# Attention sweep: order of VectorE's operations within a step, and when logits are loaded

## What was changed

In each step VectorE now does: AND, its own sides of the next step, at most one operation of putting together, and then the mask (before: AND, mask, sides, putting together). Putting together is spread over seven steps (3 to 9) instead of four (5 to 8), the sums are taken after the sides of step 1 instead of 2, and the number of sides that VectorE has in a step comes from a function of the run. The numbers in a run are then 48 (run 0), 47 (odd runs), 44 (even runs from 2 to 14) and 64 (run 15), where they were 46, and 64 in runs 14 and 15. `left` is loaded in eight pieces of 128 KB, one a step from step 4, each behind the adjacency chunk of its step.

```diff
in attention_layer (ScalarE, at value block FIRST_LEFT), the first load:
-                            act.dma_start(left[:, 0, :, :], left_t[0:HP, 0:WB].partition_broadcast(P)
-                                          ).then_inc(left_in[0], 16)
+                            n = WB // LEFT_PARTS
+                            for hh in range(HP):
+                                for part in range(LEFT_PARTS):
+                                    cols = slice(part * n, (part + 1) * n)
+                                    act.dma_start(left[:, 0, hh, cols], left_t[hh, cols].partition_broadcast(P)
+                                                  ).then_inc(left_in[0][hh], 16)
...
-def sides_on_vector(k, last_window):
-    both = last_window or k in BOTH_STEPS
-    return tuple(hh * ST + ST - 1 for hh in range(HP)) if both else ((HP - 1) * ST + ST - 1,)
-BOTH_STEPS = (1, 3, 5, 7, 10, 12, 14, 17, 19, 21, 23, 26, 28, 30)
+def sides_on_vector(run, k):
+    if run == RUNS_WITHOUT_MASKS:
+        return 2
+    if run > 0 and k <= TAKE_AT + 2:
+        return (1, 3, 2, 2)[k]
+    if run > 0 and k - 1 in SUM_AT:
+        return 1
+    if run >= PAIRS and run % PAIRS == 0 and k - 1 in ROWS_AT:
+        return 1
+    return 1 + k % 2
-TAKE_AT = 2
-SUM_AT = (5, 6, 7, 8)
-ROWS_AT = (9, 13, 18)
-TANH_AT, SQUARE_AT = 11, 16
+LEFT_FROM, LEFT_PARTS = 4, 4
+RUNS_WITHOUT_MASKS = 15
+TAKE_AT = 1
+SUM_AT = (3, 4, 5, 6, 7, 8, 9)
+ROWS_AT = (10, 14, 18)
+TANH_AT, SQUARE_AT = 12, 16
...
+        def own_sides(run, k):
+            return tuple(range(HP * ST - sides_on_vector(run, k), HP * ST))
+        def left_landed(engine, run, hh):
+            engine.wait_ge(left_in[run % 2][hh], 16 * LEFT_PARTS * (run // 2 + 1))
...
 SyncE:
-                def load_left(run):
+                def load_left(run, hh, part):
...
                 for run, w, pair, k, step in steps():
-                    if k == 0 and run + 1 < RUNS:
-                        load_left(run + 1)
                     T = MASKS_BEFORE + step + ADJ_RING - 1
                     if T < masks.total:
                         masks.load(sp, T)
+                    if LEFT_FROM <= k < LEFT_FROM + HP * LEFT_PARTS and run + 1 < RUNS:
+                        load_left(run + 1, *divmod(k - LEFT_FROM, LEFT_PARTS))
...
 ScalarE, in a step (the waits of the takes now stand ahead of the sides, the takes behind them as before):
+                    takes = list(range(WT)) if run > 0 and k == TAKE_AT else []
+                    if takes:
+                        may_take(run - 1)
...
 VectorE, the loop:
                                             ALU.bitwise_and).then_inc(sel_ready, 1)
-                    if MASKS_BEFORE + step < masks.total:
-                        masks.make(dve, MASKS_BEFORE + step, masks.place(mask, MASKS_BEFORE + step).squeeze(1), ident[:, :])
                     if step + 1 < TOTAL:
                         work_out_sides((step + 1) // STEPS, (step + 1) % STEPS, step + 1)
                     if run > 0 and k in SUM_AT:
                         put_together(run - 1, SUM_AT.index(k))
                     if w > 0 and pair == 0 and k in ROWS_AT:
                         attended(w - 1, ROWS_AT.index(k))
+                    if MASKS_BEFORE + step < masks.total:
+                        masks.make(dve, MASKS_BEFORE + step, masks.place(mask, MASKS_BEFORE + step).squeeze(1), ident[:, :])
```

More of the change, by code:

```diff
@@ L157, in attention_layer @@
         left = k.sb("left", [P, 2, HP, WB])
-        left_in = [k.sem(f"left_in{u}") for u in range(2)]
+        left_in = [[k.sem(f"left_in{u}_{hh}") for hh in range(HP)] for u in range(2)]
         masks = Masks(nc, k, adj_w, NT)
@@ L541, in attention_sweep @@
         sel = s.sb("sel", [P, SEL_RING, HP, ST, WB], U8)
-        neg_right = s.sb("neg_right", [P, STEPS, H])
+        neg_right = s.sb("neg_right", [P, NT, H])
         sums = s.sb("sums", [P, WT, COLS])
@@ L593, in load_left @@
                     pair, w = run % PAIRS, run // PAIRS
-                    rows = left_t[pair * HP:(pair + 1) * HP, w * WB:(w + 1) * WB]
-                    sp.dma_start(left[:, run % 2, :, :], rows.partition_broadcast(P)).then_inc(left_in[run % 2], 16)
+                    n = WB // LEFT_PARTS
+                    row = left_t[pair * HP + hh, w * WB + part * n:w * WB + (part + 1) * n]
+                    sp.dma_start(left[:, run % 2, hh, part * n:(part + 1) * n], row.partition_broadcast(P)
+                                 ).then_inc(left_in[run % 2][hh], 16)
                 def store_rows(w):
@@ L615, in _, with take_block, may_take @@
             def _(act):
-                def take_sums(run):
+                def take_block(run, t):
+                    act.wait_ge(block_done, run * WT + t + 1)
+                    nc.scalar.activation(sums[:, t, :], ps[:, t, 0:COLS], ACT.Copy).then_inc(taken, 1)
+                def may_take(run):
                     if run > 0:
@@ L621, in take_sums @@
                         act.wait_ge(reduced, run // PAIRS)
-                    for t in range(WT):
-                        act.wait_ge(block_done, run * WT + t + 1)
-                        nc.scalar.activation(sums[:, t, :], ps[:, t, 0:COLS], ACT.Copy).then_inc(taken, 1)
                 def take_tanh(w):
@@ L637, in _ @@
                         act.wait_ge(sel_ready, step - SIDE_RING + 1)
[L638 to L645, removed]
+                    mine = [j for j in range(HP * ST) if j not in own_sides(run, k)]
+                    takes = list(range(WT)) if run > 0 and k == TAKE_AT else []
+                    if takes:
+                        may_take(run - 1)
+                    for j in mine:
+                        hh, t = j // ST, k * ST + j % ST
+                        h = pair * HP + hh
+                        if k == 0 and j % ST == 0:
+                            left_landed(act, run, hh)
+                        op = nc.scalar.activation(side[:, step % SIDE_RING, hh, j % ST, :], left[:, run % 2, hh, :],
+                                                  ACT.Sign, bias=right[:, t, h:h + 1])
                     op.then_inc(side_act, 1)
-                    if run > 0 and k == TAKE_AT:
-                        take_sums(run - 1)
+                    for t in takes:
+                        take_block(run - 1, t)
                     if w > 0 and pair == 0 and k == TANH_AT:
@@ L652, in _ @@
                         take_squares(w - 1)
-                take_sums(RUNS - 1)
+                may_take(RUNS - 1)
+                for t in range(WT):
+                    take_block(RUNS - 1, t)
                 take_tanh(NW - 1)
@@ L660, in _ @@
                 sel32 = sel[:, :, :, :, :].rearrange("p u h t i -> p u h (t i)").bitcast(UINT32)
-                own_sides = 0
+                sides_made = 0
                 OPS = 6
@@ L665, in put_together @@
                     w, pair = run // PAIRS, run % PAIRS
-                    link = Chain(dve, chain_dve, run * OPS + (0, 1, 4, 6)[stage])
+                    link = Chain(dve, chain_dve, run * OPS + min(stage, OPS))
                     heads = slice(pair * HP, (pair + 1) * HP)
@@ L676, in put_together @@
                         link(nc.vector.tensor_tensor(above, above, by_head[:, :, :, 1, 0, :], ALU.subtract))
+                    if stage == 2:
                         link(nc.vector.tensor_tensor(above, above, rows[0], ALU.mult))
+                    if stage == 3:
                         link(nc.vector.tensor_tensor(below, below, rows[1], ALU.mult))
-                    if stage == 2:
+                    if stage == 4:
                         link(nc.vector.tensor_tensor(above, above, below, ALU.add))
+                    if stage == 5:
                         link(nc.vector.reciprocal(rec[:, :, :], above[:, :, :, D]))
-                    if stage == 3:
+                    if stage == 6:
                         if pair == 0 and w > 0:
@@ L705, in attended @@
                                                 ALU.add).then_inc(reduced, 1)
-                nc.vector.tensor_scalar(neg_right[:, :, :], right[:, ST - 1::ST, :], -1.0, None, ALU.mult).then_inc(setup, 1)
+                nc.vector.tensor_scalar(neg_right[:, :, :], right[:, :, :], -1.0, None, ALU.mult).then_inc(setup, 1)
                 dve.wait_ge(setup, 1)
                 def work_out_sides(run, k, step):
[L711 to L715, removed]
+                    nonlocal sides_made
+                    seen = set()
+                    for j in own_sides(run, k):
+                        hh, t = j // ST, k * ST + j % ST
                         h = run % PAIRS * HP + hh
+                        if k == 0 and hh not in seen:
+                            left_landed(dve, run, hh)
+                            seen.add(hh)
                         nc.vector.tensor_scalar(side[:, step % SIDE_RING, hh, j % ST, :].bitcast(U8), left[:, run % 2, hh, :],
-                                                neg_right[:, k, h:h + 1], 255.0,
```

(5 more changed lines are left out.)

## The program it belongs to

```python
# N = 8192 rows of C = 128 channels, H = 4 heads of D = 32; adj is N x N, few ones
h = (x_tan @ W.T).reshape(n, H, D)
e_l = jnp.einsum('nhd,hd->nh', h, a_l)
e_r = jnp.einsum('nhd,hd->nh', h, a_r)
logits = jax.nn.leaky_relu(e_l[:, None, :] + e_r[None, :, :], negative_slope=0.2)
logits = jnp.where((adj + eye > 0)[:, :, None], logits, -1e30)
attn = softmax(logits, axis=1)
out = jnp.einsum('ijh,jhd->ihd', attn, h).reshape(n, -1)
out = silu(out + bias)
x = x + expmap0(out)          # then a mamba block, A @ hidden, and a mixture of experts
```

## Where the time went without the edit

| what | value |
|---|---|
| median of the timed runs | 2579.12 us |
| the profiled execution's own time | 2592.28 us |
| span of its slowest core (core 7) | 2590.6 us |
| spans of all cores | 2560.1 to 2590.6 us |
| mean granted clock, cores 0 to 3 / 4 to 7 (median) | 0.939 / 0.916 |
| busy over the span: TensorE / VectorE / ScalarE | 87% / 87% / 71% |
| first and last side on VectorE | 117.8 us / 1748.2 us |
| load of `left` (15 in the sweep, first and last issue) | 117.9 us / 1546.1 us |
| `left`: KB each, median to landing | 1024.0 KB, 10.5 us |
| adjacency chunk: KB each, median to landing | 512.0 KB, 3.9 us |
| VectorE's masks waiting for adjacency, 60 to 1800 us | 62.0 us, 16 times, longest 7.0 us |

### Profiler output for the unedited kernel

How to read it: one execution, slowest core, us unless ns; L and a number is a source line. 1 busy time by engine, 2 the same in 40 slices (tenths; PEclk the granted TensorE clock), 3 DMA queues, 4 the chain that set the end, 5 groups by cost and what they waited for, 6 DMA issues and landing times. The chain is left out here.

```text
span 2590.6 us, 65319 instructions; the slowest of 8 cores (2560.1 to 2590.6 us)
## 1 busy us (share of the span) xinstructions
PE 2248.7 (87%) x28051; PEld 1964.6 (76%) x28051; DVE 2262.9 (87%) x3512; ACT 1844.5 (71%) x2627; POOL 320.3 (12%) x343
## 2 busy tenths in 40 slices
PE   4198988988989989899899998893699999969999
PEld 4198988988979989888899997892566666644455
DVE  6899999998999999899999899995799999974355
ACT  4498988988889879898898886773466666642111
POOL 0000000000000000000000000000277777720000
PEclk8599999999999999999998799995599999989888
DMA  8666656556556555565664665204000000049400
GB/s 236 165 191 179 194 166 182 179 175 185 173 171 192 172 169 183 177 181 170 183 195 157 180 177 158 90 2 148 1 1 1 1 1 1 1 139 317 128 5 5
DMA packets 111628, 345.43 MB, mean 133 GB/s; under 512 B 11157, under 2 KB 21653, under 8 KB 110058
## 3 DMA queue, kind: packets, MB, share of 16 engines
q1 hardware_dynamic: 108618, 339.45, 43.1%
q10 hardware_dynamic: 2720, 1.79, 0.4%
HBM read 336.35 MB, written 4.85 MB: 132 GB/s over the span
## 5 line engine op out<-in xcount | busy, mean ns | idle before, releaser
L644 ACT ACTIVATE att_side<-gat_left,gat_right 128x1024 int8<-128x1024 f32 x1276 | 1353.1, 1140 | 191.8 <-DVE att_sel L733 189.0
L752 PE MATMUL att_ps_v<-gat_vals,att_sel 128*128 128x132 f16 x16384 | 1172.8, 225 | 193.4 <-DVE att_sel L733 166.0
L752 PEld LDWEIGHTS att_ps_v<-gat_vals,att_sel 128*128 128x128 fp8e4 x16384 | 1022.8, 99 | 230.6 <-DVE att_sel L733 195.6
L760 PE MATMUL att_ps_v<-gat_vals,gat_mask 128*128 128x132 f16 x8192 | 714.4, 223 | 0.0
L733 DVE TENSOR_TENSOR att_sel<-att_side,gat_mask 128x1024 uint32<-128x1024 uint32 x512 | 627.1, 1225 | 22.8 <-PE att_ps_v L760 3.7
L717 DVE TENSOR_SCALAR att_side<-gat_left,att_neg_right 128x1024 uint8<-128x1024 f32 x772 | 554.4, 746 | 0.0
L760 PEld LDWEIGHTS att_ps_v<-gat_vals,gat_mask 128*128 128x128 fp8e4 x8192 | 549.6, 98 | 0.0
L132 DVE TENSOR_SCALAR gat_mask<-gat_adjr 128x1024 uint8<-128x1024 f32 x512 | 351.7, 687 | 72.5 <-DMA gat_adjr<-in_adj_w_dram 70.1
L884 POOL MEMSET ssm_ident<- 128x128 f32 x1 | 0.2, 204 | 1769.5 <-POOLq L586 1769.5
L1266 DVE SCALAR_TENSOR_TENSOR scan_cv<-scan_raw,ssm_cw,scan_cv 128x512 f32<-128x512 f32 x144 | 149.2, 1036 | 9.8 <-ACT scan_raw L1184 7.9
L1664 ACT ACTIVATE gnn_th<-gnn_ps_h 128x512 f32<-128x512 f32 (+1 forms) x48 | 28.6, 596 | 126.4 <-PE gnn_ps_h L1869 126.3
(11 more groups left out here) (289 smaller groups left out, 2323.5 us busy)
## 6 DMA issues: line engine op xcount, KB each, us to landing
gat_adjr<-in_adj_w_dram SPq DMA_DIRECT2D x512, 512.0 KB, 3.9
gnn_adjr<-in_adj_own_dram SPq DMA_DIRECT2D x16, 2048.0 KB, 17.7
gat_left<-left_t SPq DMA_DIRECT2D x15, 1024.0 KB, 10.5
gat_mask<-in_x_dram SPq DMA_DIRECT2D x4, 1024.0 KB, 12.7
att_d<-att_att SPq DMA_DIRECT2D x8, 512.0 KB, 6.0
rows_xr<-in_x_dram SPq DMA_DIRECT2D x4, 1024.0 KB, 13.4
gnn_w<-in_w_t_dram SPq DMA_DIRECT2D x2, 1364.0 KB
gat_left<-left_t ACTq DMA_DIRECT2D x1, 1024.0 KB, 10.8
```

The costliest lines, as they stand in the source:

```text
L644: op = nc.scalar.activation(side[:, step % SIDE_RING, hh, j % ST, :], left[:, run % 2, hh, :], ACT.Sign, bias=right[:, t, h:h + 1])
L752: nc.tensor.matmul(ps[:, b, hh * HC:(hh + 1) * HC], sel[:, step % SEL_RING, hh, i, b * P:(b + 1) * P].bitcast(F8), vals[:, k * ST + i, pai ...
L760: return nc.tensor.matmul(ps[:, b, HP * HC:COLS].rearrange("p (h x) -> p h x", h=HP), masks.place(mask, w * NT + t).squeeze(1)[:, b * P:(b ...
```

## On the chip

Run time went down by 5.5%.

The changed kernel takes 2438.39 us (median of 4 runs, 2435.08 to 2439.16); the kernel before takes 2580.13 us in the same rounds. The ratio is 0.9447, 95% interval 0.9431 to 0.9463: 142 us less, where 85 us less was forecast and 2466 us was the low end of the range. The profiled execution has a span of 2437.1 us on its slowest core and 2425.1 us on its fastest.

What follows compares the result with a forecast made beforehand. VectorE's stream was taken to set the attention sweep's pace. Fourteen runs at 6.3 us gave 88 us, run 14 about 17 us, together 105 us; less 20 us for the clock, 2579 - 85 = 2494 us, range 2466 to 2528 us.

Steps and rivals of the forecast that it cites:

- the three things that leave VectorE's path: Attention sweep: the load's wait for adjacency, a mask between side and use, and fewer sides; 8 us a run.
- the one that gave gains back: Attention sweep: with three engines almost level, small waits return some gain; 6.3 us a run kept of 8.
- run 14: A run of 32 steps in the attention sweep, forecast to gain about 17 us, with 44 sides on VectorE instead of 64.
- its terms, 8 and 13: Attention sweep, run 14: 8 us as in each run, and 13 us for 20 sides fewer on VectorE.
- The levels: Per sweep run: ScalarE 92 us, TensorE 92 us at 59.6 ns a matmul, VectorE near 94 us after the change.
- the 20 us taken off for TensorE's clock: Off the 105 us gain: nothing won where the clock is low, and a busier TensorE granted less; 85 us left.
- a low clock lets TensorE set the pace: Attention sweep: where the clock is low TensorE sets the pace and nothing is won; part of the 20 us.
- The order of side and mask: VectorE's step: sides beside the AND put a mask between a side and its use; 0.12 us a step, 3.6 a run.
- The wait for chunks: The mask's wait for adjacency behind the 1 MB logits load: 62.0 of 70.1 us, 4.1 us a run, almost all to go.
- The numbers of sides that VectorE makes: VectorE's sides: mean 45.6 instead of 46 in runs 1 to 13, 0.3 us; 44 instead of 64 in run 14, 13 us.
- eight pieces keep the load from getting in the way: Logits load: eight pieces behind the adjacency loads should leave almost none of the 4.1 us a run of wait.

## Afterwards

### Why the prediction was wrong

The direction was right, and so were the three things that leave VectorE's path. The size was not: 2438 us was measured, 2494 us forecast, 2466 us the low end. The steps that failed are two deductions from a sum that was right before them.

- The main cause: VectorE's stream of operations sets the length of the attention sweep, and the change took 134.8 us out of that stream (1633.3 us to 1498.5 us from the first to the last AND, core 3). About half is one wait. Before, a 1024 KB load of logits went out ahead of an adjacency chunk once a run, and VectorE waited 68.2 us in all for chunks; with that load alone moved to step 4 behind a chunk, in the kernel before, the wait was 2.6 us and the sweep 68.4 us shorter. A side (one 128x1024 comparison) costs 0.78 us directly before the AND that needs it and 0.66 us otherwise; it stands there 430 times before and 25 times after, 405 x 0.12 = 49 us, and VectorE makes 23 sides fewer, 15 us. Together that is 132 of the 134.8 us.
- The first step that failed is the one that gave gains back. The prediction had 8 us a run, then kept 6.3 us because VectorE, ScalarE and TensorE would be nearly level. 14 x 1.7 = 24 us were given up so, and 4 us more in run 14, put at 17 us where its terms, 8 and 13, give 21. The levels were put at 92 us a run for ScalarE and for TensorE. With one VectorE side left out of most steps (137 us of its work) the sweep fell by only 41.3 us: odd runs stopped at about 89 us, where TensorE and ScalarE are both full, and even runs at 94.5 us, where ScalarE and its wait for TensorE's sums are. So the levels do lie close below VectorE. But being close cost nothing: in the changed kernel runs 1 to 14 last 92.4 to 97.0 us, and VectorE's waits for the other two engines, behind the 2.2 us ahead of the first AND, come to between nothing (cores 1 and 2) and 2.1 us (core 5) in the whole sweep. That the three buffers each for sides and ANDs take up what is uneven is the likely reason, but no run changed their number.
- The second step that failed is the 20 us taken off for TensorE's clock. It went the other way. Before, on core 3, the clock fell to 1.2 GHz for some microseconds behind most waits for a chunk; after, no such fall is left in the sweep. The mean granted clock there was 0.94 to 0.98 over the eight cores before and is 1.00 on all of them after. That a low clock lets TensorE set the pace was right as a mechanism, but it was the kernel before that paid for it: on its core 4, granted 0.81 from 1100 to 1300 us, VectorE waited 16.5 us for TensorE in the sweep, on core 3 0.2 us, and cores 4 and 5 gained the most from the change (143.5 and 145.4 us). 28 + 20 = 48 us of the miss of 56 us are these two deductions. Without them the prediction's own terms give 133 us.
- The order of side and mask was put at 0.12 us a step, about 3.6 us a run. With the mask put back ahead of the sides, the sweep was 42.3 us longer: 360 sides x 0.12 us. Right. The Trainium skill, "VectorE: DVE Perf Modes", section "The DRAIN you can't avoid", reports that eight chained copies took the same time with a semaphore after each as with one at the end. Here a side costs 0.78 us when the next operation awaits it and 0.66 us when another stands between, so this case differs from that, and the measurement decides.
- The wait for chunks was put at 4.1 us a run; with 68.2 us on core 3 it was 4.5 us, and nearly all of it went.
- The numbers of sides that VectorE makes were put at 0.3 us a run and 13 us in run 14. With the old numbers put back the sweep was 36.1 us longer: 15 us of sides, and 21 us in which VectorE waited, always before the AND of step 2. The likely reason is that ScalarE now takes the sums a step earlier, right ahead of the sides of that step; the earlier takes were not tried by themselves. That second part was not in the prediction. It is not a gain by itself; it is what the earlier takes would have cost without the new numbers.
- That eight pieces keep the load from getting in the way was wrong as a reason: with one 1024 KB transfer behind the chunk of step 4 the sweep lasted 1498.6 to 1504.1 us over the cores, with the pieces 1498.5 to 1500.7 us.
- Undone one by one in the changed kernel, the order, the place of the load and the numbers cost 42.3, 38.4 and 36.1 us in the sweep, 117 us of the 134.8 us. They do not simply add: the place is worth 68 us in the old order and 38 us in the new one.
- A small part of the gain is outside the sweep. From the last AND to the end core 7 needed 841 us before, cores 0 to 3 812 to 816 us, and every core 808 to 816 us after. Core 7 before was granted 0.87 in its last 290 us, core 3 0.97 in its last 260 us; whether that belongs to the change is left open.
- Open too: in later executions of the kernel before, single cores took as little as 2523 us where the slowest took 2571 to 2620 us. The profile before has no such core (2560.1 to 2590.6 us), so what those cores did not lose is not known.

### What to carry to other kernels

Where one engine's stream is the length of a stage, add up its distances from start to start and forecast that sum; take something off for nearly level neighbours only where the trace shows the engine waiting for them. Try a large transfer on the queue of a steady stream behind a chunk, not ahead of one: moving a single transfer so, with three chunk buffers, gave half of this change. And put an independent VectorE operation between a result and its use on the same engine, where 0.12 us a time was 42 us here.

### What the runs showed of the hardware

TensorE's clock followed short stretches with little work. Two windows around one of the waits for a chunk before (core 3: stretch, length, busy PE, PEld, DVE, ACT, POOL, clock, DMA share, GB/s):

```profile
424.00:431.00 7.00, 2.73 (x45) 2.38 (x42) 1.80 (x3) 3.70 (x4) 0.00 (x0) 1.00 0.82 221
431.00:438.00 7.00, 5.47 (x50) 5.47 (x51) 6.90 (x9) 5.32 (x5) 0.00 (x0) 0.54 0.63 195
```

While VectorE waits for a chunk TensorE is busy 2.73 of 7 us, and then it is granted 0.54, nearly all of it at 1.2 GHz, while it has work again. The Trainium skill, "TensorE: Matmul & The Clock Gate", section "HAM oscillation — how this bites in real kernels", describes waits for a DMA between bursts of matmuls, each followed by a start at the low clock. The trace agrees in kind; here it is VectorE that waits for the DMA, and TensorE runs short of work behind it. On core 3 the falls cost the sweep nothing that can be seen, since VectorE was the limit: it waited 0.2 us for TensorE. A long stretch at a lowered clock did cost something. On core 4 of the kernel before (window, and VectorE's wait in the sweep: us, times, longest):

```profile
1100.00:1300.00 200.00, 198.07 (x2916) 197.00 (x2914) 186.43 (x237) 174.46 (x176) 0.00 (x0) 0.81 0.59 176
DVE att_sel L733 <- PE att_ps_v L760: 16.5, 23, 0.8
```

With 0.81 granted TensorE is busy 198 of 200 us, VectorE only 186.

There were two sources of the short falls. With only the load moved in the kernel before, those about 14 us behind a run's start were gone, and those at 25 to 28 us were left, where three operations of putting together stand in one step (core 3 of that kernel):

```profile
519.00:524.00 5.00, 4.45 (x78) 4.27 (x76) 4.97 (x6) 5.00 (x5) 0.00 (x0) 1.00 0.92 261
524.00:529.00 5.00, 2.66 (x47) 2.48 (x45) 4.90 (x8) 3.40 (x5) 0.00 (x0) 1.00 0.52 149
529.00:533.00 4.00, 4.00 (x43) 4.00 (x44) 3.66 (x6) 2.49 (x3) 0.00 (x0) 0.57 0.44 137
```

In the changed kernel, with one such operation a step, there are none of either kind on core 3, and none on that core with the mask put back ahead of the sides or with the old numbers of sides, which both keep one such operation a step. With the load put back whole and ahead, only those at 13 to 16 us came back. My expectation for the moved load, that all would go, missed that second source.
